# Query/key weights in fp32 on SyncE's queue, converted by GpSimd

**Trace summary.** The page is one execution under the profiler, slowest core; times in us unless marked ns, Lnnn a source line. Parts: engine busy times, 40 slices in busy tenths (PEclk is TensorE's granted clock), DMA queues, the critical chain, the costliest instruction groups (busy, mean ns, idle before and its releaser), DMA issues.

```text
span 1135.9 us, 14830 instructions; the slowest of 8 cores (1123.9 to 1135.9 us)
## 1 busy us (share of the span) xinstructions
PE 1072.5 (94%) x4920; PEld 482.6 (42%) x4920; DVE 677.3 (60%) x773; ACT 107.2 (9%) x196; POOL 263.5 (23%) x242
## 2 busy tenths in 40 slices
PE   0689999969999999999999999999999999999998
PEld 0234444424444444444444444444444444444443
DVE  3468986666676467655765576557655765575001
ACT  3566761000000000000000000000000000000000
POOL 1343441011121222222222221222122212122112
PEclk9899999989999999999999999999999999999999
DMA  8999986999999979998999899989998999896223
GB/s 252 250 260 326 323 278 182 271 306 296 305 320 323 288 274 303 314 301 285 294 327 306 276 293 327 289 296 295 327 299 286 291 324 291 272 308 225 74 74 111
DMA packets 106267, 313.59 MB, mean 276 GB/s; under 512 B 12112, under 2 KB 13264, under 8 KB 106192
## 3 DMA queue, kind: packets, MB, share of 16 engines
q1 hardware_dynamic: 64800, 234.98, 64.6%
q10 hardware_dynamic: 37008, 67.19, 16.6%
q0 software_dynamic: 4384, 10.49, 6.3%
HBM read 285.34 MB, written 33.55 MB: 281 GB/s over the span
## 4 chain that ended last, share of the span: by engine, by line
PE 64%; DMA 18%; DVE 9%; issue 5%; POOL 2%; ACT 1%; SPq 0%; DVEq 0%; ACTq 0%; POOLq 0%
PE PS L669 57%; DMA STG<-wf 10%; PE PS L623 3%; DMA R<-xr 3%; DVE WR L520 3%; DMA STG<-wa 2%; PE PS L679 2%; DVE STG L507 1%; PE PS L641 1%; DMA WR<-wh 1%; DMA XN<-xs 1%; DVE XN L469 1%; DVE MS L489 1%; DVE SMALL L446 1%; POOL R L303 1%
## 5 line engine op out<-in xcount | busy, mean ns | idle before, releaser
L669 PE MATMUL PS<-WR,XN 128*128 128x512 bf16 x4096 | 910.3, 380 | 12.8 <-DVE WR L520 8.8
L669 PEld LDWEIGHTS PS<-WR,XN 128*128 128x128 bf16 x4096 | 400.6, 98 | 499.2 <-issue 21.5
L342 POOL TENSOR_TENSOR R<-R 128x512 f32<-128x512 f32 x128 | 185.4, 1448 | 663.3 <-DMA R<-xr 663.1
L527 DVE TENSOR_TENSOR R<-PS,R 128x512 f32<-128x512 f32 x128 | 88.0, 688 | 274.2 <-PE PS L679 152.4
L520 DVE TENSOR_TENSOR WR<-STG 128x1024 bf16<-128x1024 f32 x128 | 175.9, 1374 | 90.6 <-DMA STG<-wf 80.5
L507 DVE TENSOR_TENSOR STG<-STG,BME 128x1024 f32<-128x1024 f32 x128 | 165.0, 1289 | 23.5 <-DMA STG<-wa 21.7
L623 PE MATMUL PS<-WR,XN 128*128 128x512 bf16 x512 | 122.6, 399 | 21.9 <-DVE XN L469 21.2
L489 DVE TENSOR_REDUCE MS<-STG 128x16 bf16<-128x1024 int32 x117 | 136.0, 1210 | 5.3 <-DMA STG<-mask 5.1
L623 PEld LDWEIGHTS PS<-WR,XN 128*128 128x128 bf16 x512 | 51.3, 103 | 85.7 <-issue 34.0
L469 DVE STREAM_TRANSPOSE XN<-R 128x512 f32<-128x512 f32 x64 | 40.8, 685 | 15.7 <-POOL R L303 11.3
L679 PE MATMUL PS<-R,WH 128*128 128x512 bf16 x128 | 49.0, 383 | 0.0
(11 more groups left out here) (47 smaller groups left out, 194.6 us busy)
## 6 DMA issues: line engine op xcount, KB each, us to landing
STG<-wa SPq DMA_DIRECT2D x128, 512.0 KB, 7.8
STG<-wf SPq DMA_DIRECT2D x128, 512.0 KB, 6.4
STG<-mask SPq DMA_DIRECT2D x117, 512.0 KB, 7.9
R<-xr ACTq DMA_DIRECT2D x128, 256.0 KB, 7.8
out<-R ACTq DMA_DIRECT2D x128, 256.0 KB, 7.0
XN<-xs SPq DMA_DIRECT2D x39, 512.0 KB, 19.9
STG<-xs SPq DMA_DIRECT2D x25, 512.0 KB, 10.3
XN<-mask SPq DMA_DIRECT2D x11, 512.0 KB, 18.3
```

Source lines behind the costliest of these rows:

```text
L342: g.tensor_tensor(xres(j), xres(j), bias_c(c), op=ALU.add)\
L527: v.tensor_tensor(xres(j), bank(j % 7), xres(j), op=ALU.add)\
L669: return t.matmul(bank(j % 7), xn[:, ti, u % NJ, two, :], wc[:, u % RING, two, :], start=(u % NJ == 0 and two == 0), stop=False)
```

**Timings so far.**

| | us |
|---|---|
| time, median of 3 runs (lowest to highest) | 1141.61 (1139.03 to 1154.92) |
| time of the profiled execution | 1138.2 |
| its span on the slowest core | 1135.9 |
| TensorE busy with matmuls (94% of the span) | 1072.5 |
| VectorE busy (60%) | 677.3 |
| ScalarE busy (9%) | 107.2 |
| GpSimd busy (23%) | 263.5 |
| TensorE busy from 0 to 20, 20 to 40, 40 to 60, 60 to 80 us | 0.56, 6.92, 14.93, 17.46 |
| share of the 16 DMA engines in the same stretches | 0.83, 1.03, 0.98, 1.02 |

**Reference program.**

```python
xn = layernorm(x)                                   # x: 8 x 2048 x 4096, fp32
bm = mask.reshape(Nb, 32, Kb, 32).sum(axis=(1, 3)) > 0
w = weight, with every 32 x 32 block kept where bm, else 0
prb = einsum('bsk,nk->bsn', xn, w) + bias
q, k = xn @ Wq.T, xn @ Wk.T                         # 8 experts of 32 columns each
s = softmax((q * k).sum(per expert) / sqrt(32))     # over the experts
h = einsum('bsi,eri->bser', xn, A)                  # rank 16 per expert
ffn = xn @ W.T + b + einsum('bse,bser,eor->bso', s, h, Bm)
out = x + prb + ffn
```

**Change tried.** The eight loads by GpSimd (`qk_load`) are gone. Each half of a chunk (128x1024 fp32, 512 KB) is now a piece in SyncE's queue and takes a staging slot; one stands ahead of each of the pieces 4 to 19 of x, which are those of tiles 1 to 4. After its normalisation of each of the tiles 0 to 3, GpSimd waits for four half pieces and copies each into WR as bf16. `gen` waits for two of these copies for a chunk.

```diff
@@ staging_plan
         for s in range(4 * ti, 4 * ti + 4):
+            if 4 <= s < 20:
+                put(("q", s - 4), "g_qk", s - 3, ti)
             put(("x", s), *applied(s), ti)
@@ sync
                 for s in range(4 * ti, 4 * ti + 4):
+                    if 4 <= s < 20:
+                        half = (s - 4) % 2 * 1024
+                        load(("q", s - 4), wqk_d[(s - 4) // 2][:, half:half + 1024])
                     load(("x", s), xs_d[s])
@@ gpsimd
-            def qk_load(i):
-                g.dma_start(WR.ap()[:, i * 2048:(i + 1) * 2048], wqk_d[i])\
-                    .then_inc(S["qw%d" % i], 16)
+            def qk_convert(i):
+                g.wait_ge(S["st%d" % SLOT["q", i]], 16 * USE["q", i])
+                g.tensor_copy(WR.ap()[:, i * 1024:(i + 1) * 1024], stage(("q", i)))\
+                    .then_inc(S["g_qk"], 1)
@@
             for r in range(NT):
                 squares(r)
+                normalise(r)
                 if r < HEAD:
-                    qk_load(2 * r)
-                    qk_load(2 * r + 1)
-                normalise(r)
+                    for i in range(4 * r, 4 * r + 4):
+                        qk_convert(i)
@@ tensor, gen
                     if ti == 0:
-                        t.wait_ge(S["qw%d" % i], 16)
+                        t.wait_ge(S["g_qk"], 2 * i + 2)
```

More of the change, by code:

```diff
@@ L232, in build_nc @@
         ["c_qm", "c_ld"] + ["st%d" % i for i in range(NSTG + NLENT)]
-        + ["qw%d" % i for i in range(8)] + ["hw%d" % i for i in range(2)]
+        + ["hw%d" % i for i in range(2)]
         + ["xr%d" % i for i in range(3)] + ["ot%d" % i for i in range(3)]
@@ L239, in build_nc @@
         + ["p_m", "p_gen", "p_last", "p_h", "p_bd", "p_tr", "p_free", "p_acc"]
-        + ["g_m2", "g_e2", "g_app", "g_xb"]
+        + ["g_m2", "g_e2", "g_qk", "g_app", "g_xb"]
     ):
```

**Outcome.** The kernel now needs 1.4% more time.

The changed kernel takes 1156.2 us (median of 4 runs, 1154.48 to 1169.77); the kernel before takes 1143.29 us beside it. The ratio is 1.0142, with a 95% interval of 1.0104 to 1.0181. The medians are 13 us apart, and the ratio is worth 16 us.

A forecast was written before the change was run, and what follows sets the result against it. Until about 70 us the kernel was taken as bound by bringing in, summing, normalising and transposing x of tiles 1 to 4 serially. Reordering was to add 0 to 3 us and nothing later, giving 1142 us, range 1129 to 1155.

The forecast's parts named there:

- Tile 0 loses some 6 us, ... but TensorE has slack there.: In the head, ScalarE takes tile 1's sums ahead of tile 0, costing tile 0 some 6 us, which TensorE's slack absorbs.
- With this lag: In the head, 5.4 us from x's first landing to a normalisation; tiles 1 to 4 normalised within 3 us of before.
- The bytes do not get cheaper: Weight loading in the head: sixteen half pieces on SyncE's queue take 25.8 us, the eight casting loads took 25.1 us.
- The slower case that was named: On GpSimd, each tile's sums stand behind its four conversions: 4.8 us added four times, 19 us, ending at 1161 us.
- Nothing after the head changes.: After the head, which lasts until about 70 us, the rest of the kernel was to stay as before.

**Why the prediction was wrong.**

The forecast was 1142 us, 0 to 3 us over the kernel before, and the changed kernel took 1156.2.

**The main cause.** x of tiles 1 to 4 lands 7.9 to 11.7 us later (means of the cores), because it stands behind weights in SyncE's queue, and the start of the kernel is one serial chain that passes such a delay on. A tile's sums are joined, the tile is normalised and transposed, and TensorE multiplies it. The join of the next tile stands behind those products in TensorE's order, and VectorE's sums of the next tile stand behind those transposes. The change delays that chain from its first link: ScalarE takes the sums of tile 1's late pieces ahead of tile 0's normalisation, and the first query/key product starts at 32.5 us instead of 26.0 (mean of the cores). Nothing later takes that up. On core 4 4.6 us at the first product are 5.6 at tile 4's join, whose x landed late, and 8.0 at the join behind the first products with A, whose loads GpSimd issued late and which ran at a lower clock. The main product starts 11.8 us late on the mean. That late x alone, of one tile, is enough was shown without the change. With only the order of x altered in the kernel before, a first product 4.9 us later gave a main product 4.4 us later and a ratio of 1.0070; 11.0 us gave 11.3 us and 1.0110.

**The step that failed: "Tile 0 loses some 6 us, ... but TensorE has slack there."** The 6 us were right (6.5 measured). The slack is TensorE's idle time, 13 us of 20 to 40 us. That idle time is the chain's own waiting, for normalisation and transposes, and a delayed chain keeps it: on core 4 the waits of 3.5 to 4.7 us between the entering tiles are there before and after, 4.4 to 4.6 us further on.

**"With this lag the four tiles are normalised at about 30, 43, 56 and 68 us, within 3 us of before."** On core 4 they were normalised at 37.5, 47.5, 61.9 and 73.8 us. Two things were wrong. Pieces of 1.61 us each were to bring the tiles in by 24.3, 37.2, 50.1 and 63.0 us; they landed at 25.9, 39.4, 53.9 and 68.9. And the lag of 5.4 us runs from the landing of a piece of tile 1 to the normalisation of tile 0. From a tile's own landing to its normalisation the kernel before took 12.9, 10.8, 14.3 and 6.8 us, because the tile also waits for the chain of the tiles ahead of it.

**"The bytes do not get cheaper"** (25.8 us against 25.1) was a little too kind. The three kernels with casting loads brought in 21.7 to 21.8 MB in the first 70 us, counted as fp32, and the five with fp32 weights 19.7 to 20.9 MB. For the change that is 0.9 MB, about 3 us at the 0.31 MB per us of before.

**The slower case that was named, four conversions ahead of each tile's sums on GpSimd, 19 us.** It named the right direction, but for a reason that did not come about, so that is luck. Four conversions took 4.0 us, and on none of the eight cores did TensorE wait for one in the first 100 us. Tile 2's sums, behind four of them, were held by VectorE. On core 4 only tile 4's stood behind a conversion that had waited for its weights (0.76 us), and tile 4's join waited longer, for ScalarE's sums.

**Is the first delay needed? No.** With ScalarE's sums of tile 1 moved behind tile 0's normalisation, the first product started at 21.1 us and the time was still 1156.69 us (ratio 1.0114), because x landed too late for the joins: those of tiles 1, 2 and 4 waited 6.36, 4.50 and 3.88 us for ScalarE's sums of it on core 4. With the weights moved four pieces down the queue, the ratio was 1.0060. With the weights taken out of SyncE's queue altogether, loaded in fp32 by GpSimd in the old order and converted, it was 1.0113: TensorE waited up to 5.14 us for conversions of late weights. So two things are each enough for much of the loss, x that lands behind weights, and fp32 weights that pass through staging and GpSimd as arranged there. In the change the first is the one that the waits show; whether the two add is not shown. How the second splits between the slower input and the conversions was not separated.

**"Nothing after the head changes."** The main product itself took 7.6 us longer in the profiled execution (mean of cores 0, 1 and 4 to 7). But the profiled execution of before took 1138.2 us, 5 us under its median, so most of this may be spread between executions; it stays open. The 11.8 us before the main product are the larger part of the 13 to 16.

**What to carry to other kernels.**

Idle time of an engine is not slack when it is that engine's wait in a chain that comes round to it again: ask whether the work that ended the wait would have come at the same time if the engine had been late. Before pieces are put between others in a queue, look for who consumes the pieces behind them first, on each engine, and what stands behind that consumer in its order; here it was the next tile's sums, ahead of this tile's normalisation. A conversion that a transfer does on the way was hard to beat where the transfer engines were busy 95% of the time: by hand it needed staging, an engine in the chain, and twice the bytes written, and in five arrangements it cost 0.6 to 1.4%.

**What the runs showed of the hardware.**

- Loads that convert fp32 to bf16 were no slower than plain ones per byte read. On core 4 of the kernel before, in the first 70 us, the casting queue held the engines for 35.9% of the time and read 8.38 MB, 3.00 us per MB, and the queue of plain loads for 59.0% and 13.21 MB, 3.13 us per MB. With all loads together the DMA engines were busy 3.09 us per MB of input before and 3.17 us in the change (means of the cores), and they were busy 96.1% and 94.7% of the time.
- Moving the fp32 loads between queues did not change the rate: 20.9 MB in 70 us on SyncE's queue alone, 20.7 MB with GpSimd issuing the weights. The Trainium skill, "DMA: Bandwidth & Descriptors", section "Issuing engines are not separate DMA queues", says that transfers started by different engines end up on the same 16 DMA engines and interleave; the trace agrees, as the two numbers just given are within 1% of each other.
- In the change, on core 4, TensorE waited 3.48 us, and the granted clock was 0.67 from 90 to 95 us and 0.64 from 95 to 100, so part of each stretch ran at the lower of the two levels. Eight products took 3.57 us there; in the kernel before, where the wait was 1.89 us and the clock stayed at 1.00, they took 1.97 us.
